# Two quarters of a head group's attention-times-value products in every other step, in place of one in every step

## The diff under test

In TensorE's program the quarter of the values for position x of the group cycle was issued in every step. Now nothing is issued when x is even, and the quarters x - 1 and x are issued, one behind the other, when x is odd. As the step index is x + 6 (modulo 16), these are the odd steps. Which products are computed, their order and their waits are the same.

```diff
                         n, x = divmod(s - 6, H)
-                        if 0 <= n < B:
+                        if 0 <= n < B and x % 2:
+
+                            values(n, x // 4, x % 4 - 1)
                             values(n, x // 4, x % 4)
```

## The program it belongs to

```python
q = split_heads(layernorm(x) @ wq + bq)         # 8 x 16 x 100 x 8
k, v = split_heads(ctx @ wk + bk), split_heads(ctx @ wv + bv)   # 8 x 16 x 1444 x 8
attn = softmax(q @ k.T / sqrt(8) + mask)         # 8 x 16 x 100 x 1444
attn = attn * group_prob                         # second layer only
x = x + tanh(gate) * (merge_heads(attn @ v) @ wo + bo)
```

## The kernel as it stood

| | |
|---|---|
| median of 3 executions | 2323.78 us (2321.44 to 2324.65) |
| profiled execution | 2315.28 us, span 2313.6 us |
| TensorE busy (matmuls) | 1944.4 us, 84% |
| VectorE busy | 1594.6 us, 69% |
| ScalarE busy | 1226.5 us, 53% |
| GpSimd busy | 946.5 us, 41% |
| 955 to 1368 us (second layer's attention) | TensorE 402.11 of 413 us, VectorE 331.79, granted clock 0.99 |
| 1485 to 1900 us (third layer's attention) | TensorE 397.86 of 415 us, VectorE 336.74, granted clock 0.97 |

### Profiler output for the unedited kernel

One profiled execution on the slowest core, in us unless ns is written; L12 is line 12 of the kernel. 1 busy time (PEld: TensorE's weight loads), 2 busy tenths in 40 slices (PEclk: granted clock), 3 DMA queues, 4 the chain that ended last, 5 costly groups with the idle time before them and its releaser, 6 DMA issues. The chain is left out here.

```text
span 2313.6 us, 42051 instructions
## 1 busy us (share of the span) xinstructions
PE 1944.4 (84%) x15713; PEld 1368.9 (59%) x15713; DVE 1594.6 (69%) x3002; ACT 1226.5 (53%) x2071; POOL 946.5 (41%) x922
## 2 busy tenths in 40 slices
PE   3489999999999977599999965399999995966668
PEld 3356556565565644488877852178887773544435
DVE  3487887777777764688887878578888875543355
ACT  0266656565565632377777742177777772212222
POOL 0166665756666642376767633044333300000000
PEclk7699999999999987799999986699999997987879
DMA  1300000000000004555555303474534300014500
GB/s 48 80 13 14 14 15 25 14 14 26 14 14 1 1 33 110 50 134 137 138 133 131 97 27 92 81 115 119 124 101 123 99 2 1 0 47 116 140 1 7
DMA packets 82883, 141.66 MB, mean 61 GB/s; under 512 B 25488, under 2 KB 63464, under 8 KB 77964
## 3 DMA queue, kind: packets, MB, share of 16 engines
q1 hardware_dynamic: 78992, 122.53, 22.6%
q10 hardware_dynamic: 3708, 16.67, 2.7%
HBM read 111.43 MB, written 27.75 MB: 60 GB/s over the span
## 5 line engine op out<-in xcount | busy, mean ns | idle before, releaser
L902 DVE CUSTOM_DVE_ANT_0 attn_prob<-attn_score,heads_bias 100x1444 f32<-100x1444 f32 x256 | 425.4, 1662 | 142.1 <-PE attn_score L750 138.0
L847 ACT ACTIVATE attn_prob<-attn_prob,attn_nmax 100x1444 f32<-100x1444 f32 x256 | 383.8, 1499 | 87.9 <-DVE attn_nmax L902 78.4
L1122 POOL TENSOR_TENSOR attn_acc<-attn_acc,attn_z 121x400 f32<-121x400 f32 (+2 forms) x352 | 366.5, 1041 | 71.1 <-ACT attn_z L1283 23.9
L1276 ACT ACTIVATE attn_z<-attn_score,attn_bias 121x400 f32<-121x400 f32 (+2 forms) x416 | 246.5, 593 | 251.9 <-PE attn_score L1159 248.8
L760 PEld LDWEIGHTS attn_ring<-k_ident,attn_prob 100*121 100x121 f32 (+1 forms) x3072 | 364.7, 186 | 24.2 <-issue 1.3
L1159 PE MATMUL attn_score<-attn_Q,attn_kT 128*121 128x400 f32 (+2 forms) x832 | 354.1, 509 | 21.1 <-DVE attn_rm L1338 17.8
L760 PE MATMUL attn_ring<-k_ident,attn_prob 100*121 100x100 f32 (+1 forms) x3072 | 363.1, 268 | 0.0
L1342 DVE SCALAR_TENSOR_TENSOR attn_rm<-attn_score,attn_bias,attn_rm 121x400 f32<-121x400 f32 (+2 forms) x384 | 242.6, 632 | 163.1 <-ACT attn_z L1276 158.6
L1170 PE MATMUL attn_av<-attn_z,attn_V 121*128 121x400 f32 (+2 forms) x832 | 354.9, 511 | 0.0
L708 POOL TENSOR_TENSOR attn_pT<-attn_pT,heads_GT 121x400 f32<-121x400 f32 x192 | 197.3, 1042 | 116.4 <-ACT attn_pT L840 115.8
L1159 PEld LDWEIGHTS attn_score<-attn_Q,attn_kT 128*121 128x121 f32 (+2 forms) x832 | 151.5, 185 | 152.2 <-issue 62.4
(11 more groups left out here) (441 smaller groups left out, 2733.3 us busy)
## 6 DMA issues: line engine op xcount, KB each, us to landing
heads_stack<-k SPq DMA_DIRECT2D x192, 270.8 KB
k<-heads_kparts SPq DMA_DIRECT2D x16, 1083.0 KB, 4.4
heads_ctxT<-ctxT ACTq DMA_DIRECT2D x12, 722.0 KB, 5.9
attn_kT<-ctxT SPq DMA_DIRECT2D x10, 722.0 KB, 8.9
attn_V<-in_ctx SPq DMA_DIRECT2D x10, 665.5 KB
ctxT<-attn_ctxT SPq DMA_DIRECT2D x8, 722.0 KB, 3.3
attn_ctx<-in_ctx SPq DMA_DIRECT2D x8, 665.5 KB
heads_Q<-q SPq DMA_DIRECT2D x16, 225.0 KB
```

Of the source, the lines that this page charges most:

```text
L847: nc.scalar.activation(p, p, ACT.Exp, bias=nmax[:, n % 2, h:h + 1], scale=-1.0, accum_out=den[:, n % 2, h:h + 1]).then_inc(prob_ready, 1)
L902: v.tensor_tensor_reduce(prob[:, s % NP, :], s_ps[0:T, 0:S2], bias[n % 2][:], 1.0, FLT_MAX, ALU.add, ALU.min, nmax[:, n % 2, h:h + 1]).the ...
L1122: nc.gpsimd.tensor_tensor(a[0:kc, :], a[0:kc, :], zz[0:kc, c, :], ALU.add).then_inc(summed, 1)
L1276: nc.scalar.activation(z[k % 3][0:kc, c, :], s_ps[i % R0][0:kc, 0:GT4], ACT.Identity, bias=MB[0:kc, c, n:n + 1]).then_inc(z_copied, 1)
```

## Forecast, written ahead of the run

TensorE and a loop through VectorE were taken as almost level in plain steps. Losses of 7 x 1.6 us (second layer), 7 x 2.0 us (third) and 2 x 4 us (last batches) sum to 33 us: 2357 us, range 2341 to 2370 us.

## On the chip

New time over old: 1.0103, so slower.

| | before | after |
|---|---|---|
| median | 2322.61 us (2318.06 to 2324.65, 4 runs) | 2347.57 us (2341.63 to 2351.28, 4 runs) |
| ratio | | 1.0103, 95% interval 1.0077 to 1.0129 |
| span of the profiled execution | 2313.6 us | 2349.6 us |
| TensorE busy | 1944.4 us, 84% | 1935.5 us, 82% |

What follows compares the result with a forecast made beforehand.

Steps and rivals of the forecast that it cites:

- Even steps with a long extra: Even steps with an extra of 0.92 us: moving the quarter out gives back 0.66 us, 3.48 becomes 2.82 us.
- even steps with four transposes: Second layer, two even steps in each of 7 batches: gain estimated at 0.3 us each.
- price of a moved quarter: Values to next scores on TensorE: 0.66 us moved from each even step to the odd one behind it.
- steps 7 and 9: Odd steps with an extra: each loses 0.66 us by taking the moved quarter.
- TensorE's room under the loop: Plain step: TensorE's own work of 2.56 us lies about 0.12 us under the loop through VectorE.
- The 0.92 us of the projection: Step with a key projection, 3.48 us: the projection holds 0.92 us before the values start, leaving 2.56 us.
- A wait was missed: Buffers: the last quarter of a group ends in the same step as before, so none comes free much later.
- plain odd step: Odd step without extras: becomes limited by TensorE at 3.22 us, a loss of 0.54 us.
- the last batches: Last batch of each of the two layers, with hardly an extra: some 4 us lost in each.

## Looking back

### Why the prediction was right

The change was forecast as 33 us slower, at 2357 us, because the even steps are held by a loop through VectorE and the odd ones by TensorE. It came out 25 us slower, at 2347.57 us. The mechanism is what the runs show; several sizes were off, one wait was missed, and a cost outside the forecast is part of the 25 us. So the nearness of the number is in part luck: the steps alone became about 18 us longer, which would be some 2341 us, the lower end of the stated range.

- **Main cause.** TensorE may write the next scores only when VectorE has found the last ones' maximum. That loop takes 2.69 us, and TensorE's own work in a plain step 2.64 us, measured with VectorE's mask-and-maximum pass over half of the columns (0.91 us in place of 1.66 us) and still one quarter of the values in every step. Moving a quarter of the values left the even step at 2.68 us, with 0.62 us of idle, and lengthened the odd one from 2.69 to 3.16 us. With VectorE's pass halved in the changed kernel too, the even step fell to 1.93 us and the sign turned: 2294.72 us with two quarters in every other step, 2306.16 us with one in every step.
- **Even steps with a long extra give time back.** Forecast: 3.48 to 2.82 us. Measured: 3.47 to 2.72 us and 3.54 to 2.79 us, 0.75 us each. The even steps with four transposes gave back 0.38 us, where 0.3 us had been estimated. With pairing left only in the three pairs of steps that profit from it, the kernel took 2312.86 us, 0.45% less than before.
- **The price of a moved quarter was mis-sized.** It was read as one figure, 0.66 us, from the start of the values to the next scores. With VectorE's pass halved a step without values is 1.93 us, with one quarter 2.64 us and with two 3.16 us: the first quarter costs 0.71 us, a second one behind it 0.52 us. With the two quarters on either side of the transposes the step took 3.49 us, so the second one then costs 0.85 us. The same shows in steps 7 and 9 of the 16 of a batch, which hold an extra: they grew by 0.48 us each, where 0.66 us was forecast. The Trainium skill, "TensorEngine Tiling (Array Packing)", Key Properties, states that a change of the tiling mode drains TensorE. The values are products in four column groups of 32 and the transposes are not, so the three prices agree with it, though no run separates such a drain from another cost of changing over.
- **TensorE's room under the loop was mis-sized.** Forecast 0.12 us from 3.48 - 0.92 = 2.56 us, measured 0.05 us. The 0.92 us of the projection were too much: before the change the transposes start 1.34 us ahead of the values in a plain step and 1.25 us ahead of the projection in the other, so the projection adds 0.92 - 0.09 = 0.83 us, close to the 3.48 - 2.64 = 0.84 us that the steps give. The two errors partly cancel: a plain odd step grew by 0.47 us where 0.54 us was forecast.
- **A wait was missed.** The prediction looked for waits only where a buffer comes free later, and expected none of weight. Here an engine arrives sooner. In step 1 of a batch the second key projection takes the ring bank of the first one, which ScalarE empties only after the exponential of step 0. With step 0 down to 2.72 us, TensorE got there too soon, and the step grew by 0.86 us. That is 0.20 us above the forecast and 0.38 us above steps 7 and 9, which have no such wait. The profile before has none either; the one after has ten, 2.8 us together at the weight loads. From the timeline after:

```profile
1120.83 0.64 ACT L865 ACTIVATE heads_k<-attn_ring,L1a_bk 128x482 f32<-128x482 f32 x1
...
1121.52 0.30 PEld L805 LDWEIGHTS attn_ring<-heads_ctxT,L1a_wkd 128*128 128x128 f32 x2 [0.28 <-ACT heads_k L865]
```

- **A cost that was not foreseen.** The lengths of undisturbed steps add up to 18 us, where the forecast sum was 33 us. Of the 15 us between, about 5 are the even steps with a long extra (0.75 us given back, not 0.66), 5 are steps 7 and 9, 4 to 5 the plain odd steps, 1 the even steps with four transposes, and 2 the last batches (3.1 us lost in each, not 4); the missed wait took back 3. Gaps of instruction issue, with the low clock behind the longest, stretched steps by another 9.4 us in the profiled execution. There are six, 0.30 to 1.67 us long, five of them inside the bursts of 48 matmuls. Each ends 2.6 to 3.3 us after a 16 KB packet of instructions started to come in by DMA, and those of one layer stand whole blocks of 256 TensorE instructions apart, so TensorE waited there for its next instructions. Cut in two by the transposes, the same work has no such gap, and with pairing in only 40 places there was none either. The Trainium skill, "Runtime: NRT & Kernel Launch", Instruction fetch mechanics, states that an engine's instructions are refilled in 16 KiB blocks of 256, by a queue of its own, and that the pace of issue hides this. The traces agree on the blocks; on the hiding they agree for the kernels with blocks of 24 matmuls and 24 weight loads, which show no gap, and not for the changed kernel with its blocks of 48.

### What to carry to other kernels

Where an engine and a loop through another one are level, as in the plain steps here, evenly spread filler work served best: moved from step to step it is lost in the light step and paid in the heavy one. Move it only out of steps that are already longer than the loop, and read the steps one by one from successive starts; here 20 pairs of steps per layer win and the others lose. Price a block of small matmuls by its place, as here the first of its kind behind another kind cost more than the next one beside it. Long bursts of small instructions have a second price, which the step lengths do not show: look for idle time of the engine on its own issue, and for the clock behind it.

### What the runs showed of the hardware

- A quarter of the values (24 matmuls with 121x100 operands into groups of 32 columns in the trace) cost 0.71 us as one block per step, 0.52 us as an addition to such a block, and 0.85 us as a second block between scores and transposes.
- TensorE stood idle for up to 1.67 us (2.23 us with VectorE's pass halved) behind nothing but its own issue, mostly inside blocks of 48 weight loads and 48 matmuls. In the kernels with blocks of 24 alone there was no such gap in the attention of the second and third layer.
- Each of the 13 gaps (six in the changed kernel, seven with VectorE's pass halved as well) ended 2.6 to 3.5 us after a 16 KB packet of instructions started to come in by DMA, and those of one layer stand whole blocks of 256 TensorE instructions apart, give or take one.
- Behind the gap of 1.67 us the granted clock was 0.51 and the 12 transposes took 2.60 us, as long as in the opening of a layer at the lower of the two clocks, and 1.41 us a few steps later. Behind the gap of 1.29 us they took 1.41 us. With VectorE's pass halved the clock fell behind gaps of 1.51, 1.76, 1.81 and 2.23 us, and not behind those of 0.31, 0.41 and 0.74 us.
